# Second attention: another order on POOL, shifts on ScalarE, FFN weights later, K and V inputs loaded during the experts

## What was changed

- POOL's stages stand in another order: gather, shared add, bias add, then the two powers. The gather takes its indices from the routing table in place; the copy of them and the wait for it are gone.
- The shift of a layer norm, minus mean times the inverse deviation, was one VectorE instruction for each of the two norms. Now VectorE makes the negated mean right behind the variance, and ScalarE multiplies.
- The FFN's weights are loaded at step 8 and not 2; their maxima, scales, rounding, widening, storing and turning stand 9 to 11 steps later. The row of down scales goes through memory by DMA, where it was turned by TensorE.
- The inputs of K and V, with the context twice, are loaded in the expert layer's loop, 4 tiles after the shared tiles, into the same buffer. The other parameters are loaded at step 1, ahead of step 1's rows.
- VectorE's low parts and the first mask stand at step 1 and not ahead of step 0; the other masks are spread to later steps.

```diff
+def load_second(sp, d, env):
+    wk, wv, ctx2 = second_inputs(env["stage"])
+    done = env["kv_loaded1"]
+    sp.dma_start(wk, d["wk"][1]).then_inc(done, 16)
+    sp.dma_start(wv, d["wv"][1]).then_inc(done, 16)
+    for k in range(2):
+        sp.dma_start(ctx2[:, :, :, k * KEYS:(k + 1) * KEYS],
+                     d["ctxT"].rearrange("p m (b k) -> p m b k", b=B)).then_inc(done, 16)
+    sp.dma_start(env["bias1"][:, :, :], d["bias"][1]).then_inc(done, 16)
...
         def _(sp):
-            sp.dma_start(pr["wq"][:, :, :], d["wq1"]).then_inc(ps_["loaded"], 16)
...
+            def load_params():
+                sp.dma_start(pr["bv"][:, :], d["bv1"]).then_inc(ps_["loaded"], 16)
+                sp.dma_start(pr["wq"][:, :, :], d["wq1"]).then_inc(ps_["loaded"], 16)
+                sp.dma_start(pr["bqrow"][:, :], d["bqrow"]).then_inc(ps_["loaded"], 16)
+                sp.dma_start(pr["mask"][:, :], d["mask16"]).then_inc(ps_["loaded"], 16)
...
-            run([(0, load)], {2: [load_late], 18: [store_weights], 20: [turn_weights]})
+            def turn_row():
+                sp.wait_ge(ps_["w_scaled"], 3)
+                for m in range(DC):
+                    sp.dma_start(d["dsc"][0:1, m * P:(m + 1) * P].rearrange("o p -> p o"), pr["dsc"][:, m:m + 1]
+                                 ).then_inc(ps_["row_ready"], 16)
+                sp.wait_ge(ps_["row_ready"], 32)
+                sp.dma_start(drow[:, :], d["dsc"][0:1, :].to_broadcast([P, D])).then_inc(ps_["row_ready"], 16)
+            run([(0, load)], {1: [load_params], 2: [load_late], 8: [load_weights], 19: [turn_row], 27: [store_weights],
+                              29: [turn_weights]})
...
         def _(pe):
-            pe.wait_ge(env["kv_loaded1"], 64)
+            pe.wait_ge(env["kv_loaded1"], 80)
...
-                 (6, exact)], {6: [down_row]})
+                 (6, exact)])
...
         def _(act):
+            def minus_mean(nmean, rstd, shift, ready, done, used):
+                def body(i, par):
+                    act.wait_ge(ready, i + 1)
+                    if i >= 2:
+                        act.wait_ge(used, i - 1)
+                    nc.scalar.activation(shift[:, par, :], nmean[:, par, :], ACT.Copy, scale=rstd[:, par, :]).then_inc(done, 1)
+                return body
...
-            run([(7, exps), (6, copy_top), (4, x_high), (8, o_copy), (5, q_high), (3, normal_x), (10, normal_out)],
-                {3: [sigmoid], 7: [copy_row], 9: [round_weights(jobs[0:3])], 10: [round_weights(jobs[3:6])],
-                 11: [round_weights(jobs[6:9])], 12: [round_weights(jobs[9:12])], 13: [round_weights(jobs[12:13])],
-                 14: [round_weights(jobs[13:14])]})
+            run([(7, exps), (6, copy_top), (4, x_high), (3, minus_mean(nmean, rstd, shift, rstd_in, shift_in, xn_done)),
+                 (8, o_copy), (10, minus_mean(nmean2, rstd2, shift2, rstd_out, shift_out, xn4_done)), (5, q_high),
+                 (3, normal_x), (10, normal_out)],
+                {13: [sigmoid], 18: [round_weights(jobs[0:3])], 19: [round_weights(jobs[3:6])],
+                 20: [round_weights(jobs[6:9])], 21: [round_weights(jobs[9:12])], 22: [round_weights(jobs[12:13])],
+                 23: [round_weights(jobs[13:14])]})
...
         def _(pool):
             def gather(i, par):
...
-                nc.gpsimd.tensor_copy(idx[:, par, :], pos[:, i, :]).then_inc(idx_done, 1)
-                wait_apart(pool, env["passed"], idx_done, i + 1)
                 for k in range(2):
                     nc.gpsimd.indirect_dma_start(
                         out=y_exp[:, par, k, :], out_offset=None, in_=d["y"][:, :],
-                        in_offset=bass.IndirectOffsetOnAxis(ap=idx[:, par, k:k + 1], axis=0)).then_inc(ld_e[par], 16)
+                        in_offset=bass.IndirectOffsetOnAxis(ap=pos[:, i, k:k + 1], axis=0)).then_inc(ld_e[par], 16)
...
-            run([(9, power(mv2, rstd2, stats_out, rstd_out, xn4_done)), (2, power(mv, rstd, stats_in, rstd_in, xn_done)), (1, add_shared),
-                 (0, gather), (4, add_bo)],
-                {2: [mask_low(0)], 4: [mask_low(1)], 8: [mask_low(2)], 10: [mask_low(3)],
-                 14: [widen_weights(0)], 15: [widen_weights(1)], 17: [widen_weights(2)]})
+            run([(0, gather), (1, add_shared), (4, add_bo), (9, power(mv2, rstd2, stats_out, rstd_out, xn4_done)),
+                 (2, power(mv, rstd, stats_in, rstd_in, xn_done))],
+                {4: [mask_low(0)], 11: [mask_low(1)], 19: [mask_low(2)], 27: [mask_low(3)],
+                 22: [widen_weights(0)], 24: [widen_weights(1)], 26: [widen_weights(2)]})
...
         def _(dve):
-            def eps(stats, mv):
+            def eps(stats, mv, nmean):
                 def body(i, par):
-                    dve.wait_ge(stats, 3 * i + 2)
+                    dve.wait_ge(stats, 4 * i + 2)
                     nc.vector.tensor_scalar(mv[:, par, 1:2], mv[:, par, 1:2], EPS, None, ALU.add).then_inc(stats, 1)
-                return body
...
-                    nc.vector.scalar_tensor_tensor(out=shift[:, par, :], in0=mv[:, par, 0:1], scalar=-1.0,
-                                                   in1=rstd[:, par, :], op0=ALU.mult, op1=ALU.mult).then_inc(done, 1)
+                    nc.vector.tensor_scalar(nmean[:, par, :], mv[:, par, 0:1], -1.0, None, ALU.mult).then_inc(stats, 1)
                 return body
...
-            run([(3, minus_mean(mv, rstd, shift, rstd_in, shift_in, xn_done)),
-                 (10, minus_mean(mv2, rstd2, shift2, rstd_out, shift_out, xn4_done)),
-                 (2, weigh_first), (2, weigh_second), (2, moments(stats_in, stat, lambda i: (weighed, 2 * i + 2))),
...
-                {0: [mask_high(0)], 3: [weight_maxima(0), mask_high(1)], 4: [weight_maxima(1), sigmoid],
-                 5: [weight_maxima(2), weight_scales], 6: [weight_inverses], 7: [mask_high(2)], 9: [mask_high(3)]})
+                {1: [masks_first], 12: [weight_maxima(0)], 14: [weight_maxima(1), sigmoid], 15: [weight_maxima(2)],
+                 16: [weight_scales], 17: [weight_inverses], 10: [mask_high(1)], 18: [mask_high(2)], 26: [mask_high(3)]})
...
@@ experts, SP @@
-            four_steps(sp, SHARED, NTILE, both)
+            for t in range(SHARED, SHARED + 4):
+                both(t, t % 4)
+            for k in range(2):
+                sp.wait_ge(w_lo[k], SHARED)
+            load_second(sp, d, env)
+            four_steps(sp, SHARED + 4, NTILE, both)
...
-            load_early(sp, 1, d, *early_inputs(stage), env["kv_loaded1"])
```

More of the change, by code:

```diff
@@ L147, in early_inputs, with second_inputs @@
     return room.take([P, size]), room.take([P, size]), room.take([P, DC, B * KEYS]), room.take([P, 3, l.nc_])
+def second_inputs(stage):
+    room = Room(stage[:, :, :].rearrange("p k c -> p (k c)"))
+    return room.take([P, DC, D]), room.take([P, DC, D]), room.take([P, DC, B, 2 * KEYS])
+def load_second(sp, d, env):
[7 more added lines that the diff above has]
+    sp.dma_start(env["bias1"][:, :, :], d["bias"][1]).then_inc(done, 16)
 def load_early(sp, L, d, wk, wv, ctxT, bias, loaded):
@@ L1037, in prepare_second @@
         "wq": sb("wq", [P, DC, D]), "wq16": sb("wq16", [P, DC, 2, D], F16), "wo": sb("wo", [P, DC, D]),
-        "ctx2": sb("ctx2", [P, DC, B, 2 * KEYS]), "sel": sb("sel", [P, 8 * P], F16), "mask": sb("mask", [P, 512], F16),
+        "sel": sb("sel", [P, 8 * P], F16), "mask": sb("mask", [P, 512], F16),
         "bqrow": sb("bqrow", [P, D]), "bq16": sb("bq16", [P, D], F16), "bv": sb("bv", [P, D]),
@@ L1043, in prepare_second @@
         "wint": sb("wint", [P, 2, IC, D], BF16), "wdint": sb("wdint", [P, DC, IC * P], BF16),
-        "sinv": sb("sinv", [P, 3, IC]), "dsc": sb("dsc", [P, DC]), "dscb": sb("dscb", [P, DC, P]),
+        "sinv": sb("sinv", [P, 3, IC]), "dsc": sb("dsc", [P, DC]),
         "clip": sb("clip", [P, 2]),
@@ L1066, in sem @@
             return ctx.enter_context(nc.semaphore(f"a1_{name}"))
-        wk, wv, ctxT, bias = early_inputs(env["stage"])
+        wk, wv, ctx2 = second_inputs(env["stage"])
+        bias = env["bias1"]
         wgu, wdT, srow, drow, cs, ident_bf = (env[n] for n in ("wgu", "wdT", "srow", "drow", "cs", "ident_bf"))
@@ L1073, in attention_second @@
         y_exp = sb("y_exp", [P, 2, 2, D])
-        idx = sb("idx", [P, 2, 2], I32)
         acc = sb("acc", [P, 2, D])
@@ L1078, in attention_second @@
         rstd, rstd2 = sb("rstd", [P, 2, 1]), sb("rstd2", [P, 2, 1])
+        nmean, nmean2 = sb("nmean", [P, 2, 1]), sb("nmean2", [P, 2, 1])
         shift, shift2 = sb("shift", [P, 2, 1]), sb("shift2", [P, 2, 1])
@@ L1138, in load_late, with load_weights @@
                 sp.dma_start(bo_row[:, :], d["bo"]).then_inc(ps_["late_loaded"], 16)
+            def load_weights():
                 for g in range(2):
@@ L1161, in turn_weights @@
                 sp.dma_start_transpose(wdT[:, :, :], d["wdi"]).then_inc(ps_["w_turned"], 16)
-            run([(0, load)], {2: [load_late], 18: [store_weights], 20: [turn_weights]})
```

(73 more changed lines are left out.)

20 lines of the change are left out of this document (2 added, 18 removed).

## What the kernel has to compute

```python
x = x + _L0_ffn_ref(_layernorm(x), ...)    # 8 experts, top 2, and a shared one
x = x + _L1_xattn_ref(_layernorm(x), ctx, ctx, Wq, bq, Wk, bk, Wv, bv, Wo, bo)   # 16 heads of 16
x = x + _L1_ffn_ref(_layernorm(x), ...)

def _L1_xattn_ref(query, key, value, ...):
    q, k, v = proj(query, Wq, bq), proj(key, Wk, bk), proj(value, Wv, bv)
    p = softmax(q @ k.T / sqrt(16))
    return (p @ v) @ Wo.T + bo

def _L1_ffn_ref(x, ...):                   # weights are rounded to 8 bits, by a scale for each row
    scale = max(abs(w), axis=1) / 127
    wq = clip(round(w / scale), -128, 127) * scale
```

## Where the time went without the edit

| | us |
|---|---|
| median of 3 executions | 1217.4 (1216.76 to 1218.19) |
| the profiled execution's own time | 1213.91 |
| its span in the trace | 1212.2 |
| PE busy | 1052.9 (87%) |
| DVE busy | 809.1 (67%) |
| ACT busy | 566.5 (47%) |
| POOL busy | 451.6 (37%) |
| first and last softmax exponential of the second attention start at | 878.0 and 1088.9 |

### One profiled run, no edit

One profiled execution on the slowest core, in us unless ns is written; L12 is line 12 of the kernel. 1 busy time (PEld: TensorE's weight loads), 2 busy tenths in 40 slices (PEclk: granted clock), 3 DMA queues, 4 the chain that ended last, 5 costly groups with the idle time before them and its releaser, 6 DMA issues. The chain is left out here.

```text
span 1212.2 us, 30486 instructions
## 1 busy us (share of the span) xinstructions
PE 1052.9 (87%) x9435; PEld 880.0 (73%) x9441; DVE 809.1 (67%) x1924; ACT 566.5 (47%) x1265; POOL 451.6 (37%) x586
## 2 busy tenths in 40 slices
PE   5678888599999799999999999996399988895957
PEld 4556666478888688888888888885299877782324
DVE  3699999387767555544445555542888889864958
ACT  1756777167666433333333333330165444434974
POOL 1467777306656200000000000002788766513657
PEclk8889999799999899999999999997599999997979
DMA  4245554448988422222111222206322622100003
GB/s 156 80 134 173 171 169 134 150 113 243 240 225 252 137 54 52 52 52 52 48 45 45 52 52 52 52 28 203 92 83 84 158 73 74 50 1 1 1 1 139
DMA packets 141087, 120.34 MB, mean 99 GB/s; under 512 B 72896, under 2 KB 129344, under 8 KB 140880
## 3 DMA queue, kind: packets, MB, share of 16 engines
q1 hardware_dynamic: 132816, 95.66, 28.5%
q0 software_dynamic: 7472, 22.20, 5.9%
q10 hardware_dynamic: 720, 1.47, 0.3%
HBM read 57.03 MB, written 46.73 MB: 86 GB/s over the span
## 5 line engine op out<-in xcount | busy, mean ns | idle before, releaser
L1845 ACT ACTIVATE e_h<-e_psH,e_b 128x256 f32<-128x256 f32 x440 | 182.5, 470 | 324.3 <-PE e_psH L1802 225.1
L1802 PE MATMUL e_psH<-eT,W_all 128*128 128x256 f16 x2640 | 303.3, 276 | 18.5 <-issue 7.9
L1802 PEld LDWEIGHTS e_psH<-eT,W_all 128*128 (+1 forms) x2640 | 260.7, 99 | 52.4 <-issue 17.5
L1818 PE MATMUL e_psY<-W_all,e_h 128*128 (+1 forms) x2640 | 297.0, 273 | 0.0
L1818 PEld LDWEIGHTS e_psY<-W_all,e_h 128*128 128x128 f16 x2640 | 257.9, 98 | 30.3
L1369 POOL MEMSET a_top<- 128x256 f32 x1 | 0.3, 311 | 429.7 <-POOLq L1604 429.7
L1953 DVE TENSOR_TENSOR e_h<-e_h 128x512 f16<-128x512 f32 x220 | 152.9, 695 | 7.6
L1951 DVE CAST e_h<-e_h 128x512 f16<-128x512 f32 x220 | 95.3, 433 | 76.9 <-ACT e_h L1845 74.1
L1962 DVE SCALAR_TENSOR_TENSOR e_y_out<-e_psY,e_b 128x256 f32<-128x256 f32 x110 | 41.5, 419 | 131.1 <-PE e_psY L1818 130.7
L1779 POOL DMA_INDIRECT xs_dram<-e_rows,e_idx x64 | 71.7, 1121 | 27.3 <-issue 17.1
L1361 ACT ACTIVATE a_pT<-a_psE 128x1024 f32<-128x1024 f32 x32 | 32.8, 1024 | 100.2 <-PE a_psE L1261 100.2
(11 more groups left out here) (229 smaller groups left out, 1799.4 us busy)
## 6 DMA issues: line engine op xcount, KB each, us to landing
stage<-in_w SPq DMA_DIRECT2D x36, 512.0 KB, 5.3
y_dram<-e_y_out SPq DMA_DIRECT2D x55, 256.0 KB, 2.2
xs_dram<-zero SPq DMA_DIRECT2D x32, 312.0 KB
a_x_in<-in_x SPq DMA_DIRECT2D x32, 128.0 KB, 2.0
a_x_res<-in_x SPq DMA_DIRECT2D x32, 128.0 KB, 2.2
x_dram<-a_x_out SPq DMA_DIRECT2D x32, 128.0 KB, 3.1
xs_dram<-a_xs SPq DMA_DIRECT2D x32, 128.0 KB, 1.7
e_rows<-xs_dram POOLq DMA_DIRECT2D x8, 512.0 KB, 5.1
```

The source lines that it names most:

```text
L1802: last = nc.tensor.matmul(psH[u][:, k * SLOT:(k + 1) * SLOT], flatW[:, bass.ds(e * 4096 + ((m * 2 + wh) * 1024 + f * P), P)], xT[:, four, ...
L1818: last = nc.tensor.matmul(psY[par][:, r * D:(r + 1) * D], h16[:, par, hh, f * SLOT + r * P:f * SLOT + (r + 1) * P], flatW[:, bass.ds(e * 4 ...
L1845: nc.scalar.activation(h32[:, u % 2, k * SLOT:(k + 1) * SLOT], psH[u][:, k * SLOT:(k + 1) * SLOT], ACT.Relu, bias=b1[:, bass.ds(e * FC + 2 ...
```

## Measured

Faster: a run takes 1.0% less time than it did.

The changed kernel takes 1203.79 us (median of 7 executions, 1198.22 to 1208.97), the kernel before 1213.86 us on the same chip (7 executions, 1212.5 to 1218.19). The ratio is 0.990, with an interval of 0.9874 to 0.9927: about 10 us faster.

What follows compares the result with a forecast made beforehand. The second attention was taken as bound by its start, waiting on loads, and by VectorE in steady steps. Gains of about 20 and 15 us, less 2 for new waits, gave 1184 us, range 1166 to 1204.

Steps and rivals of the forecast that it cites:

- The late steps: Second attention's steady steps: shifts, 1.30 us, leave VectorE, whose step falls from 7.40 to about 6.35 us; TensorE, about 6.4, bounds.
- the term of 15 us: Second attention's steady steps: some 17 slow steps gain 0.9 us each, about 15 us in all.
- The start: Start of the second attention: early K and V inputs and later weight loads start VectorE some 15 us earlier; about 20 us altogether.
- The weights: FFN weight work, 9 us, leaves the attention's start but returns at steps 12 to 17; half counted as saved.
- The way to the other side: POOL's late power delays ScalarE, 32 steps grow 1 us each, late weights delay the FFN: 1225 us; slower 0.05.

## Afterwards

### Why the prediction was right in its direction and wrong in its size

The forecast was 1184 us, 1166 to 1204, by two gains of 20 us at the start of the second attention and 15 us in its late steps; the kernel takes 1203.79, 10 us less than before, where 33 were forecast. It got faster (ratio 0.990, 0.9874 to 0.9927), as forecast, and the time lies inside the range by 0.2 us, less than its spread of 11. But the gain is a third of the forecast one: the start was read wrongly, and the gain of the late steps, of about the forecast size, came for another reason and was partly lost again.

Below, a step is the distance between the softmax exponentials of two successive tiles, which are numbered from 0, a shift is the VectorE instruction on one column that the change moved to ScalarE, and a weighing is the one that adds a routed row by its weight. All distances are from one profiled execution of each kernel.

**Main cause of the 10 us.** Late in the attention the plain step fell from 7.40 to 6.26 us, because VectorE's instructions with two tensors in memory no longer run beside POOL's there. Before, the two shifts took 0.66 and 0.71 us, where they take 0.16 alone; the second ended 0.02 us behind POOL's bias add. With only the shifts' form changed to one tensor operand in the kernel before, they took 0.215 us at most, and the kernel took 1208.36 us, a ratio of 0.9941 to the kernel before; most late steps were then 6.97 to 7.00 us, since two weighings came beside POOL's work instead and lost 0.54 us. Over the 13 steps from exponential 14 to 27 the change gained 10.6 us, and 7.2 ahead of the first exponential; of these 7.7 went back in the steps between and 1.2 behind.

**The late steps: nearly the right size, for a wrong reason.** I forecast that the shifts' 1.30 us were work that left VectorE, that a step would fall to 6.4 us and TensorE would become the bound. The step fell to 6.26 and TensorE was busy for 20.00 of 20 us at 1020 us. But about 1 us of the 1.30 was a stall, not work. I gave POOL's new order no part in this and wrote only that its shorter step keeps POOL off the path. The order does more: the gather, now first, waits for the weighing, and so POOL pauses 1.52 us exactly while VectorE weighs. With the shifts put back on VectorE under the new order, the plain step was 6.38 us; with the old order and the shifts on ScalarE it was 6.53. Each part alone takes most of the excess away, but both of these kernels took 8 us longer than the changed one (1211.56 and 1211.6 us), through long single steps and, with the old order, weighings held up by POOL. In both of these kernels the copy of the gather's indices was gone; what that copy alone is worth was not measured.

That the term of 15 us nearly came out is luck: I counted 17 slow steps of 0.9 us, and there were 13 of 1.14, which is 14.8. The weights' and masks' work in the same steps took the difference down to 10.6. Nor did I ask why the steps turned slow. Up to exponential 14 they took 6.42 us in the same kernel; they turned to 7.40 when VectorE had waited 2.36 us for gathered rows. With the new order and the weights at their old steps no such wait came, and the step was 6.26 us. Whether keeping this wait away would have been enough in the old kernel is open.

**The start: the step that failed.** I forecast that loading K and V inputs early would start VectorE some 15 us earlier; it had waited only 11.0 us for them. Its first instruction moved from 11.8 to 9.8 us behind the experts' last write-back, 2 us. It waits for four more parameters, and the change moved these loads to step 1. I had read the wait for the DMA queues' load as one for the inputs of K and V alone. With that wait taken away the first exponential came 3.0 us earlier. Another 5.8 us were won behind the first instruction, mostly since TensorE had the values ready by then, so the first weighing came 7.7 us earlier, half of what was forecast.

From the first weighing on nothing was won. Some 9 us of weight work left the stretch up to the first exponential, but it still took 27.0 us, 26.5 before. VectorE waits 6.5 us there for POOL's shared add, which stands behind a gather that waits for VectorE's previous weighing; and one weighing took 2.98 us beside two key masks. With POOL's old order the first exponential came 3.5 us earlier. So the order that helps the late steps costs the start. The start gained 7.2 us, where 20 were forecast.

**The weights: nothing was saved.** I counted half of some 9 us as saved. With the weight work put back to its old steps the start lost 1.8 us and the steps won 4.7, and the stretch was 2.9 us shorter (1202.62 us in all, which the spread doesn't tell from 1203.79). The delay moved work from a start with idle VectorE time to steps where VectorE has none: three of the steps in which the maxima and scales run take 7.8 to 8.3 us, and 6.2 to 7.1 without them. The long steps are not the weights' alone. The change put key masks on POOL into the steady steps as well, and weighings beside them took 2.60, 1.91 and 2.27 us (at 888.7, 947.5 and 1002.2 us). No run moved the masks alone, so their share of the 7.7 us is open.

**The way to the other side** that I named was that POOL's late power would hold up ScalarE by 1 us a step, and the late weights the FFN. Neither came: the plain late step is 6.26 us, and the way from exponential 27 to the FFN's first matmul is 40.0 us with the weights late or early (38.8 in the kernel before).

### What to carry to other kernels

When a tiny instruction on VectorE takes four times its usual length in some steps, look at what GpSimd does beside it before counting it as work: with two operands from memory it stood here until the other engine was done (0.71 us in place of 0.16). Here an order of stages that makes GpSimd wait for such instructions protected them better than giving the shifts one operand, which handed the stall to the next pair. Work that is hung on single steps is best put where the engine that does it is seen to wait, and early loads help only if every input of the first instruction is early.

### What was not expected of the hardware

- A VectorE instruction on 128 x 1 elements took from 0.14 to 0.72 us in the kernel before, up to 2.21 us with the shifts put back on VectorE in the changed kernel; weighings of 0.48 us took up to 3.05 us, behind a bias add and two key masks on POOL. The issue of a gather seems to hold a shift too: one begun at 1044.39 us, inside a gather's issue that ended at 1044.91, ended at 1045.05, 0.66 us long.
- TensorE's clock can fall in the middle of steady work. In four of the other kernels run (the weights early, the shifts with one operand, POOL's old order, the shifts back on VectorE) a wait of 1.97 to 2.43 us for the row maxima was followed by a stretch at 1.2 GHz, and a step of 10 to 12 us; in the kernel before a wait of 2.54 us was followed by full clock. The changed kernel's profiled execution has no such fall between 880 and 1020 us; its longest wait for the maxima there is 1.88 us. That such steps come in some executions and not in others would fit its spread of 11 us; this was not measured.
